# Attention block of 16 images: three homes for P, and turned tiles written in parts and read by halves

**Profile.** How to read it: one execution, slowest core, us unless ns; L and a number is a source line. 1 busy time by engine, 2 the same in 40 slices (tenths; PEclk the granted TensorE clock), 3 DMA queues, 4 the chain that set the end, 5 groups by cost and what they waited for, 6 DMA issues and landing times.

```text
span 4475.8 us, 76030 instructions
## 1 busy us (share of the span) xinstructions
PE 4079.6 (91%) x23168; PEld 3479.1 (78%) x23168; DVE 3161.5 (71%) x4062; ACT 2865.5 (64%) x4881; POOL 2828.9 (63%) x1708
## 2 busy tenths in 40 slices
PE   6889989999899998999989999899999989999997
PEld 5777877788787787878878787777877878778786
DVE  6777767677676776767767676676766767677674
ACT  5676666666666665666666666666666666666663
POOL 3676666567666666666666666666657666566753
PEclk9999999999999999999999999999999999999998
DMA  7768777787787777777777777777777777777785
GB/s 237 202 188 223 202 213 212 202 221 209 209 221 211 203 215 206 208 214 210 219 207 207 214 216 208 210 210 217 208 201 216 216 211 214 203 217 203 204 221 168
DMA packets 995621, 939.25 MB, mean 210 GB/s; under 512 B 62928, under 2 KB 858832, under 8 KB 995152
## 3 DMA queue, kind: packets, MB, share of 16 engines
q1 hardware_dynamic: 995152, 933.63, 75.3%
HBM read 521.81 MB, written 310.90 MB: 186 GB/s over the span
## 4 chain that ended last, share of the span: by engine, by line
PE 51%; DMA 17%; SPq 9%; POOL 8%; issue 7%; DVE 6%; ACT 1%; DVEq 0%; ACTq 0%; POOLq 0%
PE ps_f L584 17%; PE ps_o L678 14%; PE ps_s L655 13%; DMA p_scr<-prob 7%; PE ps_t L639 6%; SPq L427 6%; DMA r_scr<-rT 5%; POOL pt_lo L1185 3%; POOL K L1176 2%; DMA res<-x 2%; DMA Q<-kq 2%; DVE pt_lo L926 1%; DVE prob L932 1%; PE ps_o L629 1%; DVE nmax L920 1%
## 5 line engine op out<-in xcount | busy, mean ns | idle before, releaser
L780 ACT ACTIVATE prob<-ps_s,nmax 128x1024 f32<-128x1024 f32 x1024 | 1147.8, 1121 | 1019.7 <-DMA p_scr<-prob 872.5
L920 DVE TENSOR_REDUCE nmax<-ps_s 128x1 f32<-128x1024 f32 x1024 | 1248.2, 1219 | 685.6 <-PE ps_s L655 657.4
L1185 POOL TENSOR_TENSOR pt_lo<-pt_lo,pt_hi 128x1024 fp32r<-128x1024 f32 x512 | 1239.7, 2421 | 772.7 <-ACT pt_hi L796 745.4
L655 PE MATMUL ps_s<-K,Q 128*128 128x512 f32 x4096 | 1186.4, 413 | 118.2 <-DMA Q<-kq 61.1
L678 PE MATMUL ps_o<-pt_hi,V 128*128 128x256 f32 x4096 | 1091.7, 301 | 189.8 <-DMA p_scr<-prob 119.1
L678 PE MATMUL ps_o<-pt_lo,V 128*128 128x256 f32 x4096 | 1044.4, 290 | 0.0
L678 PEld LDWEIGHTS ps_o<-pt_hi,V 128*128 128x128 f32 x4096 | 806.3, 197 | 281.8 <-DMA p_scr<-prob 132.5
L584 PE MATMUL ps_f<-h_hi,w_ring 128*128 128x512 f32 x3024 | 1012.8, 396 | 1.5 <-issue 1.2
L655 PEld LDWEIGHTS ps_s<-K,Q 128*128 128x128 f32 x4096 | 750.7, 195 | 272.2 <-ACT prob L780 67.4
L678 PEld LDWEIGHTS ps_o<-pt_lo,V 128*128 128x128 f32 x4096 | 810.2, 198 | 3.3
L926 DVE TENSOR_TENSOR pt_lo<-ps_t,pt_hi 128x512 fp32r<-128x512 f32 x1024 | 648.0, 672 | 181.9 <-ACT pt_hi L788 181.1
(11 more groups left out here) (98 smaller groups left out, 3627.0 us busy)
## 6 DMA issues: line engine op xcount, KB each, us to landing
p_scr<-prob SPq DMA_DIRECT2D x512, 512.0 KB, 4.1
pt_lo<-p_scr SPq DMA_DIRECT2D x2048, 128.0 KB, 3.2
w_ring<-w_scr SPq DMA_DIRECT2D x251, 512.0 KB, 3.9
K<-K SPq DMA_DIRECT2D x256, 256.0 KB, 4.4
x_t<-x SPq DMA_DIRECT2D x64, 512.0 KB, 5.9
Q<-kq SPq DMA_DIRECT2D x256, 128.0 KB, 3.4
R<-r_scr SPq DMA_DIRECT2D x128, 256.0 KB, 3.7
res<-x SPq DMA_DIRECT2D x120, 256.0 KB, 3.6
```

The lines of the kernel that those rows point to most:

```text
L655: last = nc.tensor.matmul(ps_s[:, i % 2, half * HALF:(half + 1) * HALF], Q[:, par, hd, t * P128:(t + 1) * P128], keys, start=(hl == 0), st ...
L780: nc.scalar.activation(prob[:, i % 2, :], ps_s[:, i % 2, :], ACT.Exp, bias=nmax[:, i % 2:i % 2 + 1], accum_out=rsum[:, par, i:i + 1]).then ...
L920: nc.vector.tensor_reduce(nmax[:, i % 2:i % 2 + 1], ps_s[:, i % 2, :], AX, ALU.max, negate=True).then_inc(max_done, 1)
L1185: nc.gpsimd.tensor_tensor(moved_half(pt_lo, half), moved_half(pt_lo, half).bitcast(fp32), moved_half(pt_hi, half).bitcast(fp32), ALU.subtr ...
```

**Starting point.**

| what | value |
|---|---|
| median of 3 runs | 4476.52 us (4474.81 to 4488.51) |
| the profiled execution's own time | 4477.62 us |
| its span in the profile | 4475.8 us |
| mean granted TensorE clock | 0.969 of full speed |
| TensorE busy | 4079.6 us (91%) |
| VectorE busy | 3161.5 us (71%) |
| ScalarE busy | 2865.5 us (64%) |
| GpSimd busy | 2828.9 us (63%) |
| the transfer queue | 995152 packets, 933.63 MB, 75.3% of 16 engines' span |
| the chain that ended last | PE 51%, DMA 17%, SyncE's queue 9%, POOL 8%, issue 7%, DVE 6% |

**Computes.**

```python
h = _group_norm(x, norm_w, norm_b)
qkv = jnp.einsum('nchw,oc->nohw', h, qkv_w) + qkv_b[None, :, None, None]
q, k, v = jnp.split(qkv, 3, axis=1)
q = q.reshape(N, NUM_HEADS, HEAD_DIM, S)
k = k.reshape(N, NUM_HEADS, HEAD_DIM, S)
v = v.reshape(N, NUM_HEADS, HEAD_DIM, S)
scale = HEAD_DIM ** (-0.5)
attn = jnp.einsum('nhds,nhdt->nhst', q, k) * scale
attn = jax.nn.softmax(attn, axis=-1)
out = jnp.einsum('nhst,nhdt->nhds', attn, v)
out = out.reshape(N, Cc, H, W)
out = jnp.einsum('nchw,oc->nohw', out, proj_w) + proj_b[None, :, None, None]
return out + x
```

**Patch.**

`prob` gets a third home, and the tiles of eight steps take the homes 0, 1, 0, 1, 2, 0, 1, 2. A turned tile is written in four parts of 32 partitions. A half of a group is read back in one transfer of 4 KB a partition instead of four transfers, one step later, once the scores of the next tile but one are done; TensorE waits for the group's writes ahead of those scores and no longer within the products, and `half_pv_done` is gone. VectorE block-transposes the second turned tile of a group ahead of the next maximum. On SyncE the reciprocals are stored a step ahead of being read back, Q is moved and the residual loaded one step earlier. On GpSimd the split of K and Q and the low part of h stand ahead of the moved tile's subtractions. Small buffers are laid into others (`rT` into `R`), and some lines of that kind are left out here.

```diff
--- before.py
+++ after.py
@@ -66,11 +66,28 @@
 SQ = 32
 QUADS = P128 // SQ
 TURNED = TILES // 2
+PROB_HOMES = (0, 1, 0, 1, 2, 0, 1, 2)
 
 
 def by_moves(i):
 
     return i % 4 >= 2
+
+
+def home(i):
+
+    return PROB_HOMES[i % len(PROB_HOMES)]
+
+
+def written_from_home(i):
+
+    before = max(j for j in range(i - len(PROB_HOMES), i) if home(j) == home(i))
+    return before if by_moves(before) else None
+
+
+def turned_out(P, i):
+
+    return 16 * QUADS * (P * (GRP // 2) + i // 4 + 1)
 
 
 def array_tiles(P, i):
@@ -151,7 +168,7 @@
 
     w_scr = nc.dram_tensor("w_scr", [3 * PAIRS + KT, P128, 2 * KT * P128], fp32, kind="Internal").ap()
     r_scr = nc.dram_tensor("r_scr", [2, 2, S], fp32, kind="Internal").ap()
-    p_scr = nc.dram_tensor("p_scr", [GRP // 2, 2 * QUADS, P128, 2, P128], fp32, kind="Internal").ap()
+    p_scr = nc.dram_tensor("p_scr", [GRP // 2, 2 * QUADS, SQ, QUADS, 2, P128], fp32, kind="Internal").ap()
 
     with ExitStack() as ctx:
         def sb(name, shape, dt=fp32):
@@ -168,7 +185,7 @@
         V = sb("V", [P128, 2, ST, 2, 2 * D], f32r)
         pt_hi = sb("pt_hi", [P128, 2, ST, GW], f32r)
         pt_lo = sb("pt_lo", [P128, 2, ST, GW], f32r)
-        prob = sb("prob", [P128, 2, S])
+        prob = sb("prob", [P128, 3, S])
         a_hi = sb("a_hi", [P128, KT, S], f32r)
         a_lo = sb("a_lo", [P128, KT, S], f32r)
         x_t = sb("x_t", [P128, 2, S])
@@ -187,18 +204,15 @@
         nmax = sb("nmax", [P128, 2])
         rsum = sb("rsum", [P128, 2, TILES])
         rcp = sb("rcp", [P128, TILES])
-        rT = sb("rT", [TILES, P128])
         bn6 = sb("bn6", [P128, KT, 2, 6])
         gsum = sb("gsum", [P128, KT])
         gdev4 = sb("gdev4", [P128, KT, 4])
-        gmean = sb("gmean", [P128, KT])
-        gdev = sb("gdev", [P128, KT])
+        gn_md = sb("gn_md", [P128, 2, KT])
         gvar = sb("gvar", [P128, KT])
         grs = sb("grs", [P128, KT])
         m_half = sb("m_half", [P128, KT])
         one = sb("one", [P128, 1])
-        gn_a = sb("gn_a", [P128, KT])
-        gn_c = sb("gn_c", [P128, KT])
+        gn_ac = sb("gn_ac", [P128, 2, KT])
 
         ps_s = ctx.enter_context(nc.psum_tensor("ps_s", [P128, 2, S], fp32))
         ps_t = ctx.enter_context(nc.psum_tensor("ps_t", [P128, S], fp32))
...
@@ -270,6 +283,10 @@
 
         block = ctx.enter_context(nc.Block())
         last_use = BLOCKS * N_IMG - KT - 3
+
+        rT = R[0:TILES, 0:P128]
+        gmean, gdev = gn_md[:, 0, :], gn_md[:, 1, :]
+        gn_a, gn_c = gn_ac[:, 0, :], gn_ac[:, 1, :]
 
         def at_first(P):
             return isinstance(P, int) and P == 0
@@ -400,10 +417,13 @@
                 sp.dma_start(Q[D:P128, par, 0, cols].bitcast(fp32), kq32[0:D, half, :]).then_inc(q_moved[half], 16)
                 sp.dma_start(Q[0:D, par, 1, cols].bitcast(fp32), kq32[D:P128, half, :]).then_inc(q_moved[half], 16)
 
+            def store_r(P, par):
+
+                sp.wait_ge(rcopy_done, P + 1)
+                sp.dma_start(r_scr[par].rearrange("h (t s) -> (h t) s", s=P128), rT).then_inc(r_out, 16)
+
             def spread_r(P, par):
 
-                sp.wait_ge(rcopy_done, P + 1)
-                sp.dma_start(r_scr[par].rearrange("h (t s) -> (h t) s", s=P128), rT[:]).then_inc(r_out, 16)
                 sp.wait_ge(r_out, (P + 1) * 16)
                 sp.dma_start(R[0:D, :], r_scr[par, 0:1, :].broadcast_to((D, S))).then_inc(r_in, 16)
                 sp.dma_start(R[D:P128, :], r_scr[par, 1:2, :].broadcast_to((D, S))).then_inc(r_in, 16)
@@ -412,20 +432,16 @@
 
                 k = i // 4
                 sp.wait_ge(turned, P * TURNED + 2 * k + i % 2 + 1)
-                sp.dma_start(p_scr[k, :, :, i % 2, :].rearrange("j p f -> p j f"),
-                             prob[:, i % 2, :].rearrange("p (j f) -> p j f", j=2 * QUADS)).then_inc(p_out[i % 2], 16)
-
-            def read_turned(k, products):
+                for qi in range(QUADS):
+                    sp.dma_start(p_scr[k, :, :, qi, i % 2, :].rearrange("j t f -> t j f"),
+                                 prob[qi * SQ:(qi + 1) * SQ, home(i), :].rearrange("t (j f) -> t j f", j=2 * QUADS)
+                                 ).then_inc(p_out[i % 2], 16)
+
+            def read_turned(k):
 
                 for half in range(2):
-                    if products is None:
-                        sp.wait_ge(p_out[1], 16)
-                    else:
-                        sp.wait_ge(half_pv_done if half == 0 else pv_done, products[half])
-                    for j in range(QUADS):
-                        dst = moved_half(pt_lo, half)[j * SQ:(j + 1) * SQ].rearrange("p (a f) -> p a f", a=QUADS)
-                        sp.dma_start(dst.bitcast(fp32), p_scr[k, half * QUADS + j].rearrange("(a p) x f -> p a (x f)", p=SQ)
-                                     ).then_inc(pt_in[half][j], 16)
+                    src = p_scr[k, half * QUADS:(half + 1) * QUADS].rearrange("j t q x f -> (j t) (q x f)")
+                    sp.dma_start(moved_half(pt_lo, half).bitcast(fp32), src).then_inc(pt_in[half], 16)
 
             def res_use(m, c):
 
@@ -500,20 +516,22 @@
                     if not has_prev and (k := found(PREP_SLOTS, q - 2)) is not None:
                         store_w(WSTAGE + k)
                     if i == 2 and (p > 0 or has_prev):
+                        store_r(P - 1, (p - 1) % 2)
+                    if i == 3 and (p > 0 or has_prev):
                         spread_r(P - 1, (p - 1) % 2)
                     if (j := qkv_at(q - 1, has_next)) is not None and j[1] % 2 == 1:
                         load_after(blocks.index(("qkv", j[0], j[1] // 2)))
                     if (c := proj_at(q - 1, has_prev, has_next)) is not None and c % 2 == 1:
                         load_after(blocks.index(("proj", c // 2)))
-                    if (j := qkv_at(q - 4, has_next)) is not None:
-                        if j[1] < 2:
-                            copy_k(n * PAIRS + j[0], j[0] % 2, j[1])
-                        elif j[1] >= 4:
-                            move_q(n * PAIRS + j[0], j[0] % 2, j[1] - 4)
+                    if i % 4 == 1 and (i > 1 or p > 0 or has_prev):
+                        sp.wait_ge(scores_done, P * TILES + i + 3)
+                        read_turned((i // 4 - 1) % QUADS)
+                    if (j := qkv_at(q - 4, has_next)) is not None and j[1] < 2:
+                        copy_k(n * PAIRS + j[0], j[0] % 2, j[1])
+                    if (j := qkv_at(q - 3, has_next)) is not None and j[1] >= 4:
+                        move_q(n * PAIRS + j[0], j[0] % 2, j[1] - 4)
                     if (c := proj_at(q - 2, has_prev, has_next)) is not None:
                         store_res(n - 1, c)
-                    if (c := proj_at(q, has_prev, has_next)) is not None:
-                        load_res(n - 1, c)
                     if has_next:
                         if (k := found(STAT_SLOTS, q + 1)) is not None:
                             load_stat(n + 1, k)
@@ -525,10 +543,8 @@
                             else:
                                 sp.wait_ge(h_lo_done[1], 2)
                             load_x(n + 1, X_SLOTS[q])
-                    if i % 4 == 0 and i > 0:
-                        read_turned(i // 4 - 1, None if at_first(P) and i == 4 else (moved_group(P, i) - 1, product_count(P, i)))
-                    if i == 0 and (p > 0 or has_prev):
-                        read_turned(3, (P * (TURNED // 2) - 1, product_count(P, 0)))
+                    if (c := proj_at(q + 1, has_prev, has_next)) is not None:
+                        load_res(n - 1, c)
                 if has_prev and has_next:
                     store_res(n - 1, PROJ - 1)
                     results = n * (16 * PROJ // RES)
@@ -538,7 +554,10 @@
 
             over_images(sp, body)
 
-            read_turned(3, (PAIRS * N_IMG * (TURNED // 2) - 1, product_count(PAIRS * N_IMG, 0)))
+            for odd in range(2):
+                sp.wait_ge(p_out[odd], turned_out(PAIRS * N_IMG - 1, TILES - 1))
+            sp.wait_ge(pv_done, PAIRS * N_IMG * GRP - 1)
+            read_turned(3)
             sp.wait_ge(scores_done, (PAIRS * N_IMG - 1) * TILES)
             for m in range(WRING, KT):
                 w = w_scr[3 * PAIRS + m].rearrange("p (a s) -> p a s", a=2)
...
@@ -636,7 +656,7 @@
                         pe.wait_ge(pt_lo_done, 2 * array_tiles(P, i) - 1 + half)
                     for t in range(half * ST // 2, (half + 1) * ST // 2):
                         cols = slice(t * P128, (t + 1) * P128)
-                        last = nc.tensor.transpose(ps_t[:, cols], prob[:, i % 2, cols], ident[:])
+                        last = nc.tensor.transpose(ps_t[:, cols], prob[:, home(i), cols], ident[:])
                     last.then_inc(ptrans_done, 1)
 
             def scores(P, par, i):
@@ -671,14 +691,10 @@
                 for t in range(ST):
                     if g % 2 == 1 and t % (ST // 2) == 0:
```

(53 more changed lines are left out.)

**Outcome.** Faster: a run takes 1.4% less time than it did.

The changed kernel takes 4414.84 us (4412.11 to 4429.51, 4 runs), beside 4478.91 us for the kernel before (4474.81 to 4488.51, 4 runs): ratio 0.9861, 95% interval 0.9833 to 0.9888. It is faster by 64 us, less than half of the 157 us forecast; the time lies in the range of 4190 to 4440 us, near its upper end.

What follows compares the result with a forecast made beforehand. The prediction took TensorE to bound the kernel, busy 4079.6 of 4475.8 us, with nearly all gains in idle time before it. 4477 - 225 + 65 = 4317 us; it predicted 4320 us, between 4190 and 4440.

Steps and rivals of the forecast that it cites:

- 225 us of waits removed: TensorE's four waits: 110 of 119 us for writes, 50 of 61 Q's moves, 30 of 51 exponentials, 35 of 43 residual's bank.
- 65 us added: GpSimd's subtractions start later behind a split; in about half of 256 groups the product waits half a microsecond: 65 us.
- The term that was put at nothing: VectorE's block transposes ahead of maxima hold a maximum back by one transpose, mostly where the exponential waited anyway; nothing counted.
- The rival: Late reads and splits make the product wait 1.3 us in all 256 groups: 333 us added, about 4535 us; slower 0.13.
- Late reads: Reads of turned tiles start only behind the next scores; with the splits, named as what could make the product wait.

**Why the prediction was wrong.**

**The main cause.** The change removed the waits of TensorE that it was aimed at and put one new wait of about the same size in their place, because GpSimd now splits Q and K before it makes the low half that the next product needs. TensorE's wait for that half rose from 29.0 to 279.1 us. With GpSimd's order alone put back, and everything else of the change kept, it fell to 61.0 us and the kernel took 4311.56 us, ratio 0.9589, in place of 0.9861. Term by term, the forecast was 225 us of waits removed and 65 us added. Measured were 235 removed, 250 added, 9 off TensorE's other idle time and 66 off its busy time, which make the 60 us between the two profiled spans.

**What was right: the waits that go.** The prediction counted 225 us out of four TensorE waits: for writes of turned tiles 119.1, for Q's moves 61.1, for exponentials 51.5, for the residual's bank 42.6. They came to 0.3, 1.4, 21.5 and 15.8 us, so 235 us went. The third home, by which an exponential comes a tile later to a written home, is not what removed most of them: with two homes again, and the rest of the change kept, the four waits came to 92 us in place of 39, nearly all of that in exponentials. Yet that kernel took 4592.03 us, ratio 1.0219: ScalarE waited 741.6 us for writes, and TensorE was idle for 70 us and busy for 105 us more than with three homes. The term that was put at nothing, block transposes ahead of maxima, shows no cost in TensorE's waits: ScalarE's wait for maxima rose from 117.5 to 419.0 us, but TensorE's for exponentials fell to 21.5.

**What failed: the size of the term added.** The prediction named the split ahead of the subtractions, and that it concerns about half of the 256 groups. Both hold: eight of the sixteen groups of an image have a split ahead, and they hold 270.6 of the 279 us. But it gave each of them half a microsecond, 65 us in all. Measured were 270.6 us over 8 x 16 = 128 groups, 2.1 us each. The delay itself was about right (two multiplies and two subtractions of about 1.3 us; the split below takes 4.85 us). What failed is the step from the delay to the wait: the half microsecond was not followed through GpSimd's queue. Take one group of the changed kernel. ScalarE has its first high half ready at 2033.19 us of the trace, but on GpSimd a division ends at 2034.43, the split takes 4.85 us, and the first subtraction ends at 2041.87; TensorE multiplies from 2042.01, after 1.64 us of idle time. The second subtraction ends only at 2044.39, and the eight multiplies on the first half last 1.2 us against the 2.4 us of a subtraction: the product waits another 1.23 us. Five of the eight groups with a split pay twice like this, 2.3 to 2.9 us a product; they are those in which GpSimd has one more operation (a division, a low part of the output or group norm's root) in the step before the split. The other three wait once, 1.2 us. The Trainium skill, "GPSIMD Engine Reference", section 3.1, has a two-input elementwise add of 2048 fp32 columns at 4497 ns on GpSimd; half of that, an estimate of 2.25 us for 1024 columns, is 7% under the 2.42 us that a subtraction takes here.

**The rival was named and mispriced.** The sentence on how the kernel could get slower put 1.3 us on all 256 groups, 333 us added. The measured wait of 279.1 us, 250 more than before, is nearer to it than to the 65 us of the sum. It was spread otherwise (2.1 us on half of the groups, nearly nothing on six of sixteen). The kernel did not get slower, but most of the cost of that case is what took place.

**Late reads were half of the suspicion, and they cost nothing that can be seen.** With the reads released by the product and not by the scores behind it, they were issued 1.1 us sooner; the wait for the low half was 275.6 us and the time 4425.29 us, ratio 0.9841 (0.9825 to 0.9858), an interval that overlaps that of the change (0.9833 to 0.9888). ScalarE's copies of the halves began no sooner for it, so an earlier copy was not tried. But in the changed kernel the copy is done a median of 4.9 us before the subtraction starts where a split stands ahead, and 0.08 us where nothing does.

**Why it still became faster.** Idle time of TensorE explains none of it: 396.2 us before, 402.2 us after. TensorE's busy time fell from 4079.6 to 4013.1 us, 66.5 us for the same instructions, and the span by 60.5. The mean granted clock rose from 0.969 to 0.987 of full speed. The clock is at either half or full in the trace's records: at half for 273 us of the span before and for 113 us after. TensorE was busy for 251 us of these before and for 97 after, 154 less. An estimate of what that gave back is half of it, 77 us, or 60 us by the two products below (3.34 us at the lower level, 2.03 at the full one); both are near the fall of 66.5. The prediction did not count this term at all: it took nearly all that can be won for idle time. What precedes a low clock can be seen in one stretch of the kernel before. In its chain of waits, the sixteen multiplies of a product stand once at full clock and once behind a wait for Q's move (start us, us, what):

```profile
2017.32 2.03 PE ps_o L678 x16
...
2030.89 4.22 DMA Q<-kq
...
2035.15 1.20 PE ps_s L655 x4
2036.35 3.34 PE ps_o L678 x16
```

The timeline has TensorE's idle time ahead of these scores in brackets:

```profile
2035.15 1.20 PE L655 MATMUL ps_s<-K,Q 128*128 128x512 f32 x4 [3.45 <-DMA Q<-kq]
```

TensorE had stood idle for 3.45 us at 2035.15; the clock records hold half clock from 2036.31 to 2039.72, and the product in that time took 3.34 us in place of 2.03. The granted clock of that stretch before, and of the stretch after that holds the waits of 1.64 and 1.23 us (stretch, its us, busy us and count of five engines, granted clock, share of the transfer engines, GB/s):

```profile
2034.00:2041.00 7.00, 5.85 (x28) 5.46 (x29) 2.56 (x4) 4.47 (x7) 3.06 (x3) 0.76 0.58 170
```

```profile
2038.00:2046.00 8.00, 5.14 (x35) 4.37 (x34) 2.84 (x5) 3.50 (x7) 7.49 (x6) 1.00 0.42 131
```

The second stretch is idle for 2.86 us in two pieces and keeps full clock. So the change traded waits of up to 5.0 us for waits of up to 1.7 us, and the clock was higher. That the shorter pieces did this is not shown, and one run speaks against it as the whole cause. From its first matmul on, TensorE was idle for 3 us or longer 31 times before, 4 times after and 6 times with two homes; yet with two homes it was at the lower level for 239 us, near the 273 us before and not the 113 us after, and the largest of its waits, 265.4 of 472 us of idle time, came in pieces of at most 1.8 us. Why the clock rose with the change stays open. The Trainium skill, "TensorE: Matmul & The Clock Gate", Part 1, has a table of two levels of this clock, 1.2 and 2.4 GHz; the clock records of all six traces hold half and full and no other value.

**How much the new wait was worth.** With three quarters of the subtraction left out, so that no product waits for it, the kernel took 4081.52 us, 333 us below the change. Between the two profiled executions 267 us are idle time and 77 us busy time, with the clock at 0.995. That is not the price of the wait alone, since GpSimd was busy for 845 us less. With GpSimd's order put back the wait fell by 218 us, but other waits of TensorE grew, its idle time fell by 110 us, and the time by 103.

**What to carry to other kernels.**

When an operation is moved ahead of another on an in-order engine, price what it displaces and not only what it serves: here TensorE's wait for Q's moves became 60 us shorter and its wait in the product 250 us longer, while with the old order of GpSimd the wait for Q's moves is only 19.9 us. Follow one displaced operation from the moment its input is ready to the moment its reader needs it, through everything that stands ahead of it, and remember that two operations in a row on the slow engine can make a fast reader wait twice. And when waits of TensorE are exchanged, compare busy time as well as idle time: at another granted clock the same instructions cost another time.

**What the runs showed of the hardware that was not expected.**

- The same 23168 matmuls were busy for between 3936.5 us (granted clock 0.995, a quarter of the subtraction) and 4118.4 us (0.974, two homes), a spread of 182 us, or 4% of the kernel, with no shape of them changed. The clock gives about half of it: TensorE was busy at the lower level for 35 and 212 us, and half of that difference, an estimate of what the clock took, is 89 us. The rest is open; TensorE's idle stretches of over 0.15 us, 133 and 447 of them, go the same way.
- Read back as 512 KB in one transfer of 4 KB a partition, a half landed a median of 4.3 us after its issue; each of the four 128 KB transfers before took 3.2 us. Packets of the queue fell by 196608 and its share of the sixteen engines' span from 75.3% to 70.8%, and no run here shows what that is worth in time.
- A GpSimd subtraction of a quarter of the columns (128 x 256) took 767 ns and one of 128 x 1024 took 2417 ns: from these two, an estimate of 2.15 ns a column and 0.2 us that does not go with the columns.
